# Moving the loading and splitting of later weights out of setup, and the layer 1 gate chain into the shared expert

**Profiler page.** How to read it: one execution, slowest core, us unless ns; L and a number is a source line. 1 busy time by engine, 2 the same in 40 slices (tenths; PEclk the granted TensorE clock), 3 DMA queues, 4 the chain that set the end, 5 groups by cost and what they waited for, 6 DMA issues and landing times. The chain is left out here.

```text
span 1526.7 us, 38700 instructions
## 1 busy us (share of the span) xinstructions
PE 1296.9 (85%) x13108; PEld 1022.7 (67%) x13108; DVE 942.1 (62%) x2172; ACT 942.0 (62%) x1899; POOL 693.0 (45%) x544
## 2 busy tenths in 40 slices
PE   0379899877999935899897569998899999999997
PEld 0157777764666623767676546665688888888886
DVE  9357888876666743878777865555344444444443
ACT  2257788835777723767666456665466666666664
POOL 6248878803555532767657327700122322223222
PEclk9979999968999966999999579999899999999998
DMA  7354654207100006345640139976778778788782
GB/s 221 68 112 102 131 103 113 45 1 227 47 0 0 1 17 117 77 75 102 99 74 3 56 129 315 321 238 211 252 222 237 237 219 246 218 239 239 226 243 66
DMA packets 127933, 215.64 MB, mean 141 GB/s; under 512 B 19108, under 2 KB 108902, under 8 KB 115815
## 3 DMA queue, kind: packets, MB, share of 16 engines
q1 hardware_dynamic: 110240, 197.28, 45.5%
q0 software_dynamic: 14304, 16.93, 5.8%
q10 hardware_dynamic: 3304, 0.30, 0.2%
HBM read 149.14 MB, written 66.89 MB: 141 GB/s over the span
## 5 line engine op out<-in xcount | busy, mean ns | idle before, releaser
L434 POOL TENSOR_TENSOR att_p_lo<-att_p_f,att_p_hi 128x512 f16<-128x512 f32 x256 | 289.4, 1157 | 104.8 <-ACT att_p_hi L700 104.1
L1668 POOL DMA_INDIRECT out<-exp_y,exp_dest x78 | 120.9, 1550 | 329.6 <-issue 292.8
L1749 ACT ACTIVATE exp_h_f<-exp_hid,exp_b 128x256 f32<-128x256 f32 x312 | 147.8, 474 | 160.9 <-PE exp_hid L265 129.1
L1798 DVE TENSOR_TENSOR exp_h_lo<-exp_h_f,exp_h_hi 128x256 f16<-128x256 f32 x312 | 129.7, 426 | 165.6 <-ACT exp_h_hi L1751 165.6
L699 ACT ACTIVATE att_p_f<-att_score_t 128x512 f32<-128x512 f32 x256 | 156.6, 612 | 63.4 <-PE att_score_t L542 58.8
L797 DVE TENSOR_REDUCE att_neg_mx<-att_score 128x4 f32<-128x512 f32 x256 | 165.8, 678 | 41.2 <-PE att_score L526 40.8
L263 PE MATMUL exp_hid<-exp_xt_hi,exp_w 128*128 128x256 f16 x624 | 170.9, 274 | 1.8 <-DMA exp_w<-w_split 1.8
L265 PE MATMUL exp_hid<-exp_xt_hi,exp_w 128*128 128x256 f16 x624 | 171.0, 274 | 0.0
L264 PE MATMUL exp_hid<-exp_xt_lo,exp_w 128*128 128x256 f16 x624 | 170.9, 274 | 0.0
L263 PE MATMUL exp_out<-exp_w,exp_h_hi 128*128 128x256 f16 x624 | 170.6, 273 | 0.3 <-DVE exp_h_lo L1798 0.2
L264 PE MATMUL exp_out<-exp_w,exp_h_hi 128*128 128x256 f16 x624 | 170.2, 273 | 0.0
(11 more groups left out here) (267 smaller groups left out, 3784.2 us busy)
## 6 DMA issues: line engine op xcount, KB each, us to landing
exp_w<-w_split SPq DMA_DIRECT2D x78, 1024.0 KB, 5.2
qk<-att_qk SPq DMA_DIRECT2D x32, 512.0 KB, 3.2
disp_raw<-L_w SPq DMA_DIRECT2D x16, 1024.0 KB, 8.6
w_split<-disp_cut SPq DMA_DIRECT2D x16, 1024.0 KB, 5.3
early_q_st<-qk SPq DMA_DIRECT2D x96, 128.0 KB, 5.0
att_k_st<-qk SPq DMA_DIRECT2D x48, 256.0 KB, 7.9
sorted<-ffn_blank SPq DMA_DIRECT2D x1, 10140.0 KB, 33.8
exp_xg<-sorted SPq DMA_DIRECT2D x39, 260.0 KB, 3.6
```

The costliest lines, as they stand in the source:

```text
L434: nc.gpsimd.tensor_tensor(p_lo[:, bi % 2, j, :], p_f[:, j, :], p_hi[:, bi % 2, j, :], ALU.subtract).then_inc(plo_done, 1)
L1749: nc.scalar.activation(h_f[:, f % SLOTS, :], hid[f % SLOTS][:, 0:TILE], ACT.Gelu_apprx_tanh, bias=b1[par][:, f:f + 1])
L1798: nc.vector.tensor_tensor(h_lo[:, f % SLOTS, :], h_f[:, f % SLOTS, :], h_hi[:, f % SLOTS, :], ALU.subtract)\
```

**Starting point.**

| what | value |
|---|---|
| time, median of 3 executions | 1533.04 us (1532.42 to 1533.23) |
| the profiled execution | 1528.53 us, its span 1526.7 us |
| PE / DVE / ACT / POOL busy | 85% / 62% / 62% / 45% of the span |
| DMA | 215.64 MB, mean 141 GB/s |
| DMA packets, of these under 2 KB | 127933, 108902 |
| fill of `sorted` | 10140 KB, 33.8 us from issue to landing |

**Computes.**

```python
x = x + tanh(g_xattn[0]) * xattn0(layernorm(x), ctx, mask, Wq, Wk, Wv, Wo, bo)
x = x + tanh(g_ffn[0])   * ffn0(layernorm(x))
x = x + tanh(g_xattn[1]) * xattn1(layernorm(x), ctx, Wq, bq, Wk, bk, Wv, bv, Wo, bo)
x = x + tanh(g_ffn[1])   * ffn1(layernorm(x))

def ffn0(xt):
    gates = softmax(xt @ gate_w)
    topk_g, topk_i = top_k(gates, 2)
    h = gelu(einsum('nd,edh->enh', xt, w1) + b1)          # 8 experts, hidden 128
    y = einsum('enh,ehd->end', h, w2) + b2
    return einsum('end,ne,n->nd', y, two_hot(topk_i), topk_g.sum(-1))

def ffn1(x):
    vals, idx = top_k(softmax(x @ w_router.T), 2)
    acc = gelu(x @ Ws1.T + bs1) @ Ws2.T + bs2             # shared expert, hidden 1024
    acc += sum over the 2 chosen experts of vals * (gelu(x @ W1[e].T + b1[e]) @ W2[e].T + b2[e])
    return SCALE * acc
```

**Modification.** Four things change together. The host hands over x, ctx and the weights with the partition as the leading index. `setup` loads and splits only the attention weights of layer 0; GpSimd takes their lo part, ScalarE the mask. The weights of `ffn0` are loaded in `prepare` of layer 0 and split by ScalarE and GpSimd there. The attention weights of layer 1 and the shared expert's are loaded in 24 slices inside `ffn0` and split by GpSimd between its additions; the shared expert's parts go to DRAM and are read back in `prepare` of layer 1. Of that `prepare`, only the logits less their maximum and the exponential stay; the rest of the gate chain and the counting go into the first group of `shared`.

```diff
 # setup
-                weights(0)
                 for g in range(NG):
-                    sp.dma_start(k.x[:, g * GB:(g + 1) * GB, :],
-                                 t["x"][g * GB:(g + 1) * GB].rearrange("b p d -> p b d")).then_inc(x_in[g], 16)
-                weights(1)
-                sp.dma_start(w1[:], t["L0_w1"].rearrange("e (k p) h -> p e k h", p=P)).then_inc(f_in, 16)
-                sp.dma_start(w2[:], t["L0_w2"].rearrange("e h d -> h e d")).then_inc(f_in, 16)
+                    if g == 1:
+                        sp.dma_start(wa[:].rearrange("p i k n -> p (i k n)"), t["wa"][0]).then_inc(w_in, 16)
+                    sp.dma_start(k.x[:, g * GB:(g + 1) * GB, :], t["x"][:, g * GB:(g + 1) * GB, :]).then_inc(x_in[g], 16)
...
-                nc.scalar.activation(k.wa_hi[1][:], wa[:, 1], ACT.Copy).then_inc(hi_done, 1)
-                nc.scalar.activation(k.w1_hi[:], w1[:], ACT.Copy).then_inc(hi_done, 1)
-                nc.scalar.activation(k.w2_hi[:], w2[:], ACT.Copy).then_inc(hi_done, 1)
+                nc.scalar.activation(mask_row[:], mask_u8[:], ACT.Copy, scale=MASK_K).then_inc(mask_done, 1)
...
-                pool.wait_ge(hi_done, 4)
-                nc.gpsimd.tensor_tensor(k.wa_lo[1][:], wa[:, 1], k.wa_hi[1][:], ALU.subtract)
+                pool.wait_ge(hi_done, 1)
+                nc.gpsimd.tensor_tensor(k.wa_lo[0][:], wa[:], k.wa_hi[0][:], ALU.subtract)
...
-                nc.vector.tensor_tensor(k.wa_lo[0][:], wa[:, 0], k.wa_hi[0][:], ALU.subtract)
-                nc.vector.tensor_scalar(mask_row[:], mask_u8[:], MASK_K, None, ALU.mult).then_inc(mask_done, 1)
-                for i, (lo, whole, hi) in enumerate(((k.w1_lo[:], w1[:], k.w1_hi[:]), (k.w2_lo[:], w2[:], k.w2_hi[:]))):
-                    dve.wait_ge(hi_done, 5 + i)
-                    nc.vector.tensor_tensor(lo, whole, hi, ALU.subtract)
 # prepare, layer 0: ScalarE behind its last transposed tile, then GpSimd
+                if own is None:
+                    for i in range(2):
+                        act.wait_ge(w_in[i], 16)
+                        nc.scalar.activation(w_parts[i][0], w_f[i][:], ACT.Copy).then_inc(w_hi_done, 1)
                 act.wait_ge(g_step, 2)
-                nc.scalar.activation(ex[:], t1[:], ACT.Exp).then_inc(e_done, 1)
+                nc.scalar.activation(q.ex[:], q.t1[:], ACT.Exp).then_inc(e_done, 1)
...
+                    for i in range(2):
+                        pool.wait_ge(w_hi_done, i + 1)
+                        nc.gpsimd.tensor_tensor(w_parts[i][1], w_f[i][:], w_parts[i][0], ALU.subtract)
 # ffn0
+        LATE, LATE_AT = 3, (1, 3, 6)
                 sp.dma_start(t["sorted"].rearrange("(n p) r -> p n r", p=P),
                              blank[:].unsqueeze(1).to_broadcast([P, NRT * TILE // P, ROW])).then_inc(fill_sent, 16)
+                def load(g, i):
+                    src = t["wa"][1] if i == 2 else t["L1_w"][E].rearrange("p w n -> p (w n)")
+                    hold(sp, late_lo, LATE * g + i, k.held[0])
+                    sp.dma_start(late[:], src[:, bass.ds(D * g if i == 2 else 2 * D * g + D * i, D)]).then_inc(late_in, 16)
+                def one(g):
+                    for i in range(2):
+                        load(g, i)
+                        hold(sp, late_lo, LATE * g + i + 1, k.held[0])
+                        sp.dma_start(t["own_split"][:, :, bass.ds(2 * D * g + D * i, D)], late_cut[:]).then_inc(late_out, 16)
+                    load(g, 2)
+                drive(nc.sync, one)
...
+                def split_late(g, i):
+                    n = LATE * g + i
+                    part = bass.ds(D * g, D)
+                    hi, lo = (wa1_hi[:, part], wa1_lo[:, part]) if i == 2 else (late_cut[:, 0, :], late_cut[:, 1, :])
+                    hold(pool, late_in, 16 * (n + 1), k.held[2])
+                    if i < 2:
+                        hold(pool, late_out, 16 * (2 * g + i), k.held[2])
+                    nc.gpsimd.tensor_copy(hi, late[:]).then_inc(late_hi, 1)
+                    hold(pool, late_hi, n + 1, k.held[2])
+                    nc.gpsimd.tensor_tensor(lo, late[:], hi, ALU.subtract).then_inc(late_lo, 1)
                 def one(g):
                     for e in range(E):
                         add_scaled(g, e)
+                        if e in LATE_AT:
+                            split_late(g, LATE_AT.index(e))
                     add_bias(g)
 # shared: TensorE counts after project(cur, 3) of the first group, not ahead of it
+                        if opening and f == 3:
+                            count()
 # shared: VectorE, in the first group, between the h_lo steps
                 def dispatch(f):
                     if f == 0:
+                        softened(nc, then, q)
+                        picked_best(nc, then, k, q, q.v1, q.r1, q.hot1)
+                    elif f == 1:
+                        picked_best(nc, then, k, q, q.v2, q.r2, q.hot2)
+                    elif f == 2:
+                        choices()
+                    elif f == 3:
+                        gates()
+                    elif f == 4:
                         count_up()
-                    elif f == 1:
+                    elif f == 5:
                         bases()
-                    elif f == 2:
+                    elif f == 6:
                         places()
-                    elif f in (3, 4):
-                        slot(f - 3)
-                    elif f == 5:
+                        slot(0)
+                    elif f == 7:
+                        slot(1)
                         tile_experts()
```

More of the change, by code:

```diff
@@ L127, in setup @@
         a = Pool_(nc, ctx, "set")
-        wa = a.sb("wa", [P, 2, 4, KT, D], F32)
-        w1 = a.sb("w1", [P, E, KT, HID0], F32)
-        w2 = a.sb("w2", [P, E, D], F32)
+        wa = a.sb("wa", [P, 4, KT, D], F32)
         wr = a.sb("wr", [P, 2, KT, E], F32)
@@ L138, in setup @@
         x_in = [a.sem(f"x_in{i}") for i in range(NG)]
-        w_in = [a.sem(f"w_in{i}") for i in range(2)]
-        small_in, f_in = a.sem("small_in"), a.sem("f_in")
+        w_in, small_in = a.sem("w_in"), a.sem("small_in")
         hi_done, dve_done, pool_step, six = a.sem("hi_done"), a.sem("dve_done"), a.sem("pool_step"), a.sem("six")
@@ L147, in _ @@
             def _(sp):
-                def weights(l):
-                    for i in range(4):
-                        sp.dma_start(wa[:, l, i], t["wa"][l, i].rearrange("(k p) n -> p k n", p=P)).then_inc(w_in[l], 16)
-                weights(0)
                 for g in range(NG):
-                    sp.dma_start(k.x[:, g * GB:(g + 1) * GB, :],
-                                 t["x"][g * GB:(g + 1) * GB].rearrange("b p d -> p b d")).then_inc(x_in[g], 16)
-                weights(1)
-                sp.dma_start(w1[:], t["L0_w1"].rearrange("e (k p) h -> p e k h", p=P)).then_inc(f_in, 16)
-                sp.dma_start(w2[:], t["L0_w2"].rearrange("e h d -> h e d")).then_inc(f_in, 16)
+                    if g == 1:
+                        sp.dma_start(wa[:].rearrange("p i k n -> p (i k n)"), t["wa"][0]).then_inc(w_in, 16)
+                    sp.dma_start(k.x[:, g * GB:(g + 1) * GB, :], t["x"][:, g * GB:(g + 1) * GB, :]).then_inc(x_in[g], 16)
                 sp.wait_ge(mask_done, 1)
@@ L175, in _ @@
                 act.dma_start(wr[:], t["wr"].rearrange("l (k p) e -> p l k e", p=P)).then_inc(small_in, 16)
-                act.wait_ge(w_in[0], 64)
-                nc.scalar.activation(k.wa_hi[0][:], wa[:, 0], ACT.Copy).then_inc(hi_done, 1)
+                act.wait_ge(w_in, 16)
+                nc.scalar.activation(k.wa_hi[0][:], wa[:], ACT.Copy).then_inc(hi_done, 1)
                 act.wait_ge(small_in, 16 * NSMALL)
@@ L182, in _ @@
                 nc.scalar.activation(k.brow[0:1, :, :], rows[:], ACT.Copy).then_inc(hi_done, 1)
+                nc.scalar.activation(mask_row[:], mask_u8[:], ACT.Copy, scale=MASK_K).then_inc(mask_done, 1)
                 nc.scalar.activation(k.gain[:], g_in[:], ACT.Tanh).then_inc(gain_done, 1)
-                act.wait_ge(w_in[1], 64)
-                nc.scalar.activation(k.wa_hi[1][:], wa[:, 1], ACT.Copy).then_inc(hi_done, 1)
-                act.wait_ge(f_in, 32)
-                nc.scalar.activation(k.w1_hi[:], w1[:], ACT.Copy).then_inc(hi_done, 1)
-                nc.scalar.activation(k.w2_hi[:], w2[:], ACT.Copy).then_inc(hi_done, 1)
             @block.gpsimd
@@ L219, in _, with gather @@
                     nc.vector.memset(k.q_st[i][0:KROWS], 0.0)
+                def gather(g):
+                    for b in range(g * GB, (g + 1) * GB):
+                        dve.wait_ge(six, b + 1)
+                        nc.vector.bn_aggr(k.stats[:, b, :], st6[:, b, :])
                 for g in range(NG):
@@ L224, in _ @@
                         nc.vector.bn_stats(st6[:, b, :], k.x[:, b, :]).then_inc(six, 1)
[L225 to L229, removed]
-                nc.vector.tensor_tensor(k.wa_lo[0][:], wa[:, 0], k.wa_hi[0][:], ALU.subtract)
```

(148 more changed lines are left out.)

**Outcome.** Run time stayed within half a per cent, down by 0.33%.

The changed kernel takes 1526.38 us (median of 20 executions, 1522.61 to 1534.64) against 1532.56 us for the kernel before (20 executions, the three of the table above among them). The ratio is 0.9967, 95% interval 0.9956 to 0.9978: faster by 5.1 us, 3.4 to 6.7 (the two medians alone lie 6.2 us apart). The forecast was 4.4 us slower.

What follows compares the result with a forecast made beforehand. The prediction took the path to run through setup, the first layer's routing and the shared expert, with a wait added in the first feed-forward stage: -12.5 + 1.4 - 4.5 + 18 + 2 = +4.4, so 1537 us, range 1514 to 1544.

Steps and rivals of the forecast that it cites:

- the term for that stage: Routing of layer 1: the prediction gave no term for GpSimd's split of the shared expert's weights there.
- Setup: Start of the kernel: without splitting weights not yet needed, it ends with GpSimd's split near 25.3 us, -12.5 us.
- The gate chain inside the shared expert's first group: Shared expert: TensorE starts about 9.5 us earlier, 5 given back where VectorE's steps overrun its pace, -4.5 us.
- The wait behind the fill: First feed-forward stage: late loads queue behind the 10 MB fill, so GpSimd's fifth addition comes late, +18 us.
- the catching up: First feed-forward stage: TensorE, near its full load, was said not to catch up after the 18 us stall.
- the splits and a lower clock: First feed-forward stage: 24 small splits, mostly in GpSimd's idle time, and a lower clock after the stall, about +2 us.
- The prediction's way to a faster kernel: First feed-forward stage: late slice moves beside the fill, no 18 us stall, near 1517 us; chance of faster 0.30.
- The conversions ahead of the exponential: First layer's routing: ScalarE converts two 128x2048 weights, 1.91 us each, before the exponential; about half hides, +1.4 us.

**Why the prediction was wrong.**

**The main cause.** The kernel got 5.1 us faster and not 4.4 us slower because the change takes four long GpSimd passes out of the routing of layer 1, where three of them held up VectorE. The step of the prediction that failed is the term for that stage: there was none, so it stood at nothing without a reason. There GpSimd used to split the shared expert's weights, which looks off the path, since it was done some 29 us before the stage was. But while it ran, four VectorE steps that take 1.38 us lasted 9.99 us; with the passes gone, the stage from its first step to the logits fell from 38.23 to 29.93 us. With the split alone put back into that stage of the changed kernel, the stage took 39.06 us and the kernel 1535.73 us, 0.29% slower than before, while the changed kernel beside it was 0.37% faster. These 0.29% are 4.4 us, the forecast's own figure, by coincidence: the errors named below remain in it and nearly cancel.

**Setup: right in size, not in what ends it.** The forecast was 12.5 us for dropping splits that nobody needed yet, with GpSimd's own split as the new end; it was 11.8 us. GpSimd's split ended at 24.80, but VectorE ended setup at 26.05: its subtraction of 128x32 lasted 2.54 us, until GpSimd's split was done, where it took 0.17 us before the change, and two small steps came behind it. The split itself took 4.06 us, not the 4.52 us of the row that priced it.

**The gate chain inside the shared expert's first group: right.** The forecast was to start 9.5 us earlier by moving the gate chain into that group, and to give back 5 where the chain's steps between VectorE's `h_lo` steps (the lo part of the hidden values) overrun TensorE's pace. The first `h_lo` came 9.51 us earlier and the group took 4.76 us longer, a net of -4.75 against the -4.5. The overruns lie at both ends of the group, as forecast: from one `h_lo` to the next it took 4.19 and 3.48 us at the start and 3.42 and 3.87 at the end, against 2.2 to 3.0 before. That both sizes are so close is partly luck, since neither was worked out from a row.

**The wait behind the fill: the mechanism right, the catching up missed.** The forecast was that the first slice of a later weight, issued behind the 10 MB fill in one queue, would make GpSimd's fifth addition 18 us later, that TensorE would not catch up, and 2 more for the splits and a lower clock. The slice landed 33.5 us after its issue, 0.23 us after the fill. Counted from the memset ahead of the fill, the fifth addition came 20.9 us later than before (41.55 against 20.67), and the stage ended 17.45 us later: 3.4 us were made up. The clock did fall: TensorE was busy for 5.12 of the 19 us from 365 to 384, and the granted clock averaged 0.72 there and 0.80 in the next 16 us, between its two levels of 1.2 and 2.4 GHz, where the kernel before had the upper level, 1.00, from 371 to 420. With the fill on ScalarE's queue the stage took 187.58 us, the 187.61 of before, and the kernel 1509.96 us. The Trainium skill, in "DMA: Bandwidth & Descriptors", section "Queues, rings and completion order", says that each DMA engine goes round the queues that have work, while within one queue descriptors are taken in order. The traces agree: 33.5 us to land in the fill's queue, 6.3 to 7.1 us beside a fill in another, 2.1 to 2.7 us after it. The prediction's way to a faster kernel, a slice that slips past the fill, did not come about: the time fell for a reason that neither the forecast nor this rival named.

**The conversions ahead of the exponential: mis-sized.** The prediction said that two ScalarE copies would delay the gates of layer 0 by 1.4 us, about half of them hidden (half of two copies of 1.91 us is 1.9 us, not 1.4). The gates came 5.43 us later: 2.38 from the copies, of whose 3.70 us some 1.3 were hidden, and 3.08 because one VectorE step of 0.42 us lasted 3.50 us beside GpSimd's new passes. The second part is the same effect as in the routing of layer 1, with the other sign, and the prediction had it in neither place.

**The sum.** The terms measured in the traces are -11.80 + 5.43 + 17.45 - 8.30 - 9.51 + 4.76 = -1.97 us. From the forecast's +4.4, the routing of layer 1 takes off 8.3 and the gates put back 4.0, which leaves about 0; the smaller loss in the feed-forward stage (-2.55), setup (+0.7) and the shared expert (-0.25) do the rest. The measured difference is -5.1 us, -3.4 to -6.7, so some 3 us more lie outside these six stages, where the prediction had no term either. The six repeat to 0.4 us from one trace of a kernel to the next. All other stages together do not: they took 1210.8 and 1214.5 us in two traces of the kernel before, and 1207.0 to 1215.6 in four traces of kernels with the change (attention 1 alone 294.29 to 300.97). Whether the change makes them shorter on average, by the layout of its loads or otherwise, the runs don't settle.

**What to carry to other kernels.**

An engine that ends early is not therefore off the path. Before a term is set to zero, compare the lengths of the other engines' like instructions inside and outside the stretch in which it works: four steps of 1.38 us that take 9.99 us show it in one row. Where a transfer is needed soon, see what stands ahead of it in its queue; here one issue on another queue was worth 17 us of the stage.

**What the runs showed of the hardware.**

A long GpSimd pass holds some VectorE instructions until it ends and leaves others alone. Held were fp32 normalising steps from SBUF to SBUF (one of 3.44 us, ending 0.15 us after a 4.07 us pass) and subtracting or comparing steps with two SBUF inputs (2.54 instead of 0.17 us, 3.50 instead of 0.42 us). Not held, beside the same pass as the last of these, was a reduction with one SBUF input (0.42 us). GpSimd's passes took 4.05 to 4.07 us beside held steps. It can be GpSimd that waits: in setup of the kernel before, its pass began at 25.47, inside a VectorE subtraction with two SBUF inputs that ended at 26.08, and took 4.52 us.

The Trainium skill, in "SBUF — State Buffer", section "SBUF: two separate sides", says that VectorE and GpSimd share a pair of SBUF ports, that whoever starts first keeps it for the whole instruction, and that on VectorE's side this concerns steps in a two-port mode or with two SBUF inputs. The rows agree for the steps with two SBUF inputs. That the normalising steps, with one wide input, run in a two-port mode is not shown here; that they are held is. Where both engines' records start within 0.05 us (859.43 on VectorE, 859.48 on GpSimd, with the split put back), VectorE was the one that waited, so the order of such close starts does not tell who goes first.
